# Second half of layer 2's queries and keys projected in step 3; first chunk's scores in step 2; stacking DMAs one ahead

## The chip, the cores and the metric

One Trainium2 chip (trn2), one core of it. The metric is the device time of one execution in microseconds, as the median of several executions. Engines: PE is TensorE (matmuls), DVE VectorE, ACT ScalarE, POOL GpSimd, SP SyncE, which issues every DMA of this kernel.

## What is computed

A transformer of two layers on 1024 tokens of width 256. The change touches only the second layer, which adds a decayed linear attention and a mixture of experts to its input:

```python
x = x + _L0_attn_ref(xn, ...) + _L0_ffn_ref(xn, ...)
xn = _layernorm(x, axis=-1)
x = x + _L1_attn_ref(xn, ...) + _L1_ffn_ref(xn, ...)

# _L1_attn_ref: 16 heads of 16, chunks of T = 128 tokens
h = _rmsnorm(x, qkv_norm_w, eps)
qkv = h @ _weight_quant(qkv_w).T
def step(S, qkv_c):
    qi, ki, vi = qkv_c
    scores = jnp.einsum('bhtd,bhsd,hts->bhts', qi, ki, mask)
    intra = jnp.einsum('bhts,bhsd->bhtd', scores, vi)
    cross = jnp.einsum('bhtd,ht,bhde->bhte', qi, lam_t, S)
    o = scale * (intra + cross)
    kv = jnp.einsum('bhtd,ht,bhte->bhde', ki, lam_rev, vi)
    return (lam_T * S + kv, o)
out = _rmsnorm(_rmsnorm(out, norm_w, 1e-06), proj_norm_w, eps) @ _weight_quant(proj_w).T

# _L1_ffn_ref: router over 32 experts, top 8 merged into G = 8 groups
h = jnp.einsum('th,goh->tgo', x, gu)
act = jax.nn.silu(gate) * up
y = jnp.einsum('tgi,ghi->tgh', act, dn)
out = jnp.einsum('tg,tgh->th', w_tg, y)
```

## The kernel before

All matmuls are in fp32r (or bf16 transposes); where more precision is needed an operand is split into a high and a low part, ScalarE writing the high part from PSUM and VectorE the low one (the difference). The first layer, up to about 583 us, is not touched.

**The second layer** is one list of names, `L1`, an `Order`. It holds a beginning `PRE1` and then the names that `step(i)` gives for i = 1 to 8 (NT = 8 tiles of 128 tokens). Each name is one result in PSUM: TensorE writes the names in this order, each into bank n % 8 of eight, and waits in `free1` until the name that had the bank before has been read. ScalarE (`high1`) and VectorE (`low1`) read the names in the same order, each in order and without passing one over; GpSimd goes through the list too. A name that waits for anything so holds up all later ones on that engine.

The names (a number behind the underscore is the tile or chunk of 128 tokens):
- `QA{b}{c}`, `KA{b}{c}`: queries and keys, 128 features b of half c of the tokens (512), 4 matmuls each, from `projections(c)`. ScalarE and VectorE write them to `stag` (high, low), which holds one half at a time. So for c = 1 ScalarE first waits for `qk_out`, `qk_rest_out` (both spreads of half 0 in DRAM) and `qd_done` (L948 to L951).
- `GU0` to `GU3`: hidden layer of the experts for a tile, 6 matmuls each; silu on ScalarE, product with the weights `w_tg` on VectorE. After `GU3_i` VectorE makes the next tile's weights (`group_weights`: `picked`, `w_tg`).
- `WD0` to `WD2`: transposes of the down weights, once. `AT0`, `AT1`: transposes of the hidden layer. `DN`: the down product, 18 matmuls, which needs AT's and, for tile 0, WD2's low part.
- `KV`: keys and values of a chunk. `SC0` to `SC3`: scores of four heads each, 2 matmuls, from the stacks `st_q`, `st_k`; VectorE multiplies them with the causal decay into `masked`. `OC`: output of the chunk, 32 matmuls (4 more with the state, behind chunk 0), which needs the masked product of SC3. `ST`: the state. `OT`, `PO`: transposes and the output projection.

**Order of step 1 before**, where the change is made: GU0_1, GU1_1, KV_0, AT0_0, AT1_0, WD0, WD1, WD2, QA01, QA11, GU2_1, KA01, KA11, SC0_0, SC1_0, GU3_1, SC2_0, SC3_0, DN_0. Step 2: GU0_2, GU1_2, OC_0, ST_0, KV_1, AT0_1, AT1_1, GU2_2, OT_0 (behind GU2_2), SC0_1, SC1_1, GU3_2, SC2_1, SC3_1, DN_1, PO_0. All later steps are as step 2, the last one shorter.

**SyncE's queue.** Queries and keys go through DRAM (`qk_dram`): `spread(c, rest)` writes one half of half c's tokens in six DMAs of 256 KB, three with the queries once `QA1{c}` has been read by VectorE, three with the keys once `KA1{c}` has been; `spread_done` waits for them. `stack(i)` reads chunk i back in four DMAs of 192 KB into `st_q`, `st_k`, two buffers each (i % 2), so it waits for the scores of chunk i - 2. The order on the queue is the order in the code (L627 to L642): spread(0,0), done, stack(0), stack(1), spread(0,1), done, spread(1,0), spread(1,1), stack(2), done, and then stack(i) and store(i - 3) in turn. SyncE waits in this order too.

**GpSimd** makes the decayed queries `qdT` from `stag` (`decayed(c)`, four operations, L780 and L781) at the name `KA1{c}`; `OC` of chunk 1 on needs them.

Of the kernel before, what the change touches and what calls it, by code (L numbers as in the profile page):

```python
# [74 lines left out]
def transformer_kernel(nc, x, w_k, w_q, w_v, w_o, w_fc, w_proj, qkv_w, qkv_norm_w, proj_w, proj_norm_w, norm_w, decay,  # L75
# [3 lines left out]
    NT, KT = TOK // P, D // P  # L79
# [15 lines left out]
    with ctx:  # L95
# [271 lines left out]
        def attention_round(u):  # L367
            return Round(LAST if isinstance(u, int) else ROUND, banks8 if isinstance(u, int) else banks4, START.n + u * ROUND.n, START.na + u * ROUND.na,
                         START.nd + u * ROUND.nd)
# [25 lines left out]
        def projections(c):  # L395
            return [f"{n}{b}{c}" for n in ("QA", "KA") for b in range(2)]

        def step(i):

            r, late_, down_ = i - 1, [None] * 4, [None] * 3  # L400
            if i == 1:
                late_, down_ = projections(1), ["WD0", "WD1", "WD2"]
            moe = [f"{n}_{i}" if i < NT else None for n in ("GU0", "GU1", "GU2", "GU3")]
            at0, at1, dn = [f"{n}_{i - 1}" for n in ("AT0", "AT1", "DN")]
            oc, st, ot, po = [f"{n}_{r - 1}" if r else None for n in ("OC", "ST", "OT", "PO")]
            kv, s0, s1, s2, s3 = [f"{n}_{r}" for n in ("KV", "SC0", "SC1", "SC2", "SC3")]
            if i < NT:
                names = [moe[0], moe[1], oc, st, kv, at0, at1, *down_, late_[0], late_[1], moe[2], ot, late_[2], late_[3], s0, s1,
                         moe[3], s2, s3, dn, po]
            else:  # L410
                names = [s0, s1, s2, s3, oc, st, kv, at0, at1, f"OC_{r}", ot, dn, po, f"OT_{r}", f"PO_{r}"]
            return [name for name in names if name]

        PRE1 = ["X00", "X10", "X01", "X11", "LG0", "LG1", "RT0", "RT1"] + projections(0) + [f"GU{j}_0" for j in range(4)]
        L1 = Order(PRE1 + [name for i in range(1, NT + 1) for name in step(i)], ACT1, DVE1, 8)
        r1 = Round(L1, banks8, 0, 0, 0)

# [84 lines left out]
        def _(sp):  # L502
# [91 lines left out]
            def stack(i):  # L594

                if i >= 2:
                    sp.wait_ge(r_ready, r1.ready(f"SC3_{i - 2}"))
                else:
                    sp.wait_ge(stacks_zero, 4)

                def heads_of(part, a):
                    return bass.AP(scratch.tensor, scratch.offset + (part * D + a * D1) * 3 * TOK + i * P,
                                   [[TOK, 3 * D1], [2 * D1 * 3 * TOK, HALF], [1, P]])

                for a in range(2):
                    rows_ = slice(64 * a, 64 * a + 3 * D1)
                    sp.dma_start(st_q[i % 2][rows_, :, a, :].bitcast(F32), heads_of(0, a)).then_inc(st_in[i % 2], 16)
                    sp.dma_start(st_k[i % 2][rows_, :, :].bitcast(F32), heads_of(1, a)).then_inc(st_in[i % 2], 16)

            def spread(c, rest):  # L610
                half_ = CH // 2
                for part, copies in enumerate(("hhl", "hlh")):
                    sp.wait_ge(r_dve, r1.read(f"KA1{c}" if part else f"QA1{c}"))
                    for n, which in enumerate(copies):
                        dst = bass.AP(scratch.tensor, scratch.offset + part * D * 3 * TOK + n * TOK + c * CH + rest * half_,
                                      [[3 * TOK, P], [P * 3 * TOK, 2], [1, half_]])
                        src = stag["hl".index(which)][:, 2 * part:2 * part + 2, rest * half_:(rest + 1) * half_].bitcast(F32)
                        sp.dma_start(dst, src).then_inc((qk_out, qk_rest_out)[rest], 16)

            def spread_done(c, rest):  # L620
                sp.wait_ge((qk_out, qk_rest_out)[rest], 96 * (c + 1))

            def store(i):
                sp.wait_ge(r_dve, r1.read(f"PO_{i}"))
                sp.dma_start(out[0].rearrange("(t p) d -> p t d", p=P)[:, i, :], acc[:, i, :]).then_inc(out_done, 16)
# [4 lines left out]
            stack(1)  # L630
            spread(0, 1)
            spread_done(0, 1)
            spread(1, 0)
            spread(1, 1)
            stack(2)
            spread_done(1, 0)
            spread_done(1, 1)
            for i in range(3, NT):
                stack(i)
                store(i - 3)  # L640
            for i in range(NT - 3, NT):
                store(i)  # L642
            sp.wait_ge(out_done, 16 * NT)

# [358 lines left out]
        def _(dve):  # L1003
            n = [0]

            def link(ins, wait=True):
                n[0] += 1
                ins.then_inc(dve_step, 1)
                if wait:
                    dve.wait_ge(dve_step, n[0])  # L1010

            def settle():
                dve.wait_ge(dve_step, n[0])
# [208 lines left out]
            with dve.Fori(0, PAIRS - 1) as u:  # L1222
                r = attention_round(u)
# [9 lines left out]
            u, r = PAIRS - 1, last_round  # L1233
# [121 lines left out]
            def over_experts(v):  # L1355
                return v.rearrange("p (t a) -> p t a", a=1).to_broadcast([P, NT, E])

            def group_weights(i):

                link(nc.vector.tensor_tensor(picked[:], hot[:], sel[:, i:i + 1, :].to_broadcast([P, G, E]), ALU.mult))  # L1360
                link(nc.vector.tensor_reduce(w_tg[:, i, :], picked[:], AX.X, ALU.add))

            def norm_low(k, c):
                dve.wait_ge(n_high, 2 * c + k + 1)
                hi, lo = [t[:, k, c * CH:(c + 1) * CH] for t in nT]
                nc.vector.scalar_tensor_tensor(out=lo, in0=r1.bank(f"X{k}{c}"), scalar=colw[:, k:k + 1], in1=hi.bitcast(F32),
                                               op0=ALU.mult, op1=ALU.subtract).then_inc(n_low, 1)

            for name in L1.names:
                if name in L1.read_by_dve:  # L1370
                    low1(name)
                if name == "X11":
                    for k in range(KT):
                        norm_low(k, 0)
                if name == "RT1":
                    dve.wait_ge(r_dve, r1.read("RT1"))
                    link(nc.vector.tensor_reduce(gs[:, 0, :], lg[:], AX.X, ALU.max))
                    nc.vector.tensor_tensor(lg[:], lg[:], gs[:, 0, :].rearrange("p (t a) -> p t a", a=1).to_broadcast([P, NT, E]),
                                            ALU.subtract).then_inc(sel_done, 1)
                    for k in range(KT):  # L1380
                        norm_low(k, 1)
                    dve.wait_ge(pb_done, 1)
                    for t in range(NT):
                        link(nc.vector.max(top[:, t, :], pb[:, t, :]), False)
                if name == "QA00":
                    settle()
                    for t in range(NT):
                        link(nc.vector.match_replace(lg[:, t, :], top[:, t, :], pb[:, t, :], 0.0), False)
                    link(nc.vector.tensor_reduce(gs[:, 1, :], top[:], AX.X, ALU.add), False)
                if name == "QA10":  # L1390
                    settle()
                    link(nc.vector.reciprocal(gs[:, 2, :], gs[:, 1, :]), False)
                    link(nc.vector.tensor_tensor(sel[:], pb[:], lg[:], ALU.subtract))
                    link(nc.vector.tensor_tensor(sel[:], sel[:], over_experts(gs[:, 2, :]), ALU.mult))
                    dve.wait_ge(hot_done, 1)
                    group_weights(0)
                if name[:3] == "GU3" and name != f"GU3_{NT - 1}":
                    group_weights(int(name[4:]) + 1)
                if name[:2] == "ST":
                    i = int(name[3:])  # L1400
                    dve.wait_ge(r_dve, r1.read(name))
                    dve.wait_ge(state_done, 1 + 2 * i)
                    for b in range(2):
                        nc.vector.scalar_tensor_tensor(out=state[:, b, :], in0=state[:, b, :], scalar=colw[:, 8 + b:9 + b],
                                                       in1=state_new[:, b, :], op0=ALU.mult, op1=ALU.add).then_inc(state_done, 1)
                    dve.wait_ge(state_done, 1 + 2 * (i + 1))
# [447 lines left out]
```

## Time and profile before

| | |
|---|---|
| median of 3 runs | 734.81 us (733.37 to 735.15) |
| profiled execution | 734.97 us, its span 733.2 us |
| TensorE busy | 686.2 us (94%), 4418 matmuls |
| VectorE busy | 519.5 us (71%) |
| ScalarE busy | 379.0 us (52%) |
| GpSimd busy | 196.8 us (27%) |
| DMA queue 1 | 34.15 MB, 18.2% of 16 engines' span |

A page of the profile shows one execution. Its parts are the busy time of each engine, the span in 40 slices, the DMA queues, the chain of work that ended last, the costliest groups of instructions, and the DMA issues. The trace behind it can be asked for the instructions of an engine in order of time (the timeline), for who waited for whom (the waits), and for busy times in a stretch (the windows). "L1742" is a line of the kernel; for TensorE in layer 2, L1433 to L1435 are the experts' matmuls (and DN's), L1715 the projections, L1742 the scores, L1772 OC, L1439 transposes. A row with "x4" merges four instructions; "[1.93 <-DMA ...]" behind a row is the idle time of the engine just before it and what ended it. Matmuls overlap, so the cost of one is read from start to start.

### The profile page before, as it was taken

What the parts mean: (1) busy time and instruction counts of PE and PEld (TensorE: products, weight loads), DVE (VectorE), ACT (ScalarE), POOL (GpSimd) and SP (SyncE); (2) the same over time, 40 slices, a digit from 0 to 9 for tenths busy, and PEclk for the clock granted to TensorE, in tenths of its full rate; (3) what the DMA queues carried; (4) which work ended last, traced back from release to release, by engine and by line L of the source; (5) the groups of instructions that cost most, each with busy time, mean ns of one, the idle gap of its engine ahead of it and who ended that gap; (6) DMA issues with size and microseconds to landing.
All of it is one profiled execution on the core that took longest, in us unless ns stands there. A gap on an engine that the chain in (4) does not pass through costs nothing.

```text
span 733.2 us, 13872 instructions
## 1 busy us (share of the span) xinstructions
PE 686.2 (94%) x4418; PEld 603.9 (82%) x4418; DVE 519.5 (71%) x1164; ACT 379.0 (52%) x832; POOL 196.8 (27%) x305
## 2 busy tenths in 40 slices
PE   3699999999999999999999999999999795899997
PEld 2478888878888888888788888888887774899997
DVE  5776778667876777776677767776767983775774
ACT  3546646563764466455637654664558571322322
POOL 2324202310430133023103411330233382411313
PEclk9779999999999999999999999999999998899999
DMA  8400200010001001000200010010033019854230
GB/s 286 158 1 16 62 1 0 14 61 0 14 19 42 0 14 60 1 0 14 61 0 3 18 54 0 14 32 0 1 80 91 12 46 213 216 89 63 51 51 22
DMA packets 40253, 34.49 MB, mean 47 GB/s; under 512 B 4994, under 2 KB 39074, under 8 KB 39970
## 3 DMA queue, kind: packets, MB, share of 16 engines
q1 hardware_dynamic: 40226, 34.15, 18.2%
q8 instruction: 15, 0.25, 0.2%
q14 instruction: 12, 0.10, 0.0%
HBM read 24.18 MB, written 9.96 MB: 47 GB/s over the span
## 4 chain that ended last, share of the span: by engine, by line
PE 82%; DVE 9%; ACT 3%; issue 2%; DMA 2%; SPq 1%; POOL 1%; DVEq 0%; ACTq 0%
PE gp L1433 11%; PE gp L1435 11%; PE gp L1434 11%; PE tp L1439 9%; PE sc L1488 6%; PE sc L1483 5%; PE sc L1484 5%; PE sc L1772 4%; PE gp L1439 3%; PE tp L1433 3%; PE tp L1435 2%; PE tp L1434 2%; PE tp L1557 2%; DMA qk_scratch<-stagh 1%; PE sc L1486 1%
## 5 line engine op out<-in xcount | busy, mean ns | idle before, releaser
L691 POOL TENSOR_SCALAR prob<-prob,rinv 128x1024 f32<-128x1024 f32 (+7 forms) x128 | 95.9, 751 | 208.2 <-DVE rinv L1130 208.2
L852 ACT ACTIVATE prob<-sc,nmax 128x1024 f32<-128x1024 f32 (+7 forms) x128 | 95.4, 745 | 86.6 <-DVE nmax L1125 86.6
L1125 DVE TENSOR_REDUCE nmax<-sc 128x1 f32<-128x1024 f32 (+7 forms) x128 | 96.5, 754 | 54.9 <-PE sc L1488 53.8
L1439 PE MATMUL tp<-ident,prob 128*128 128x128 f32 x576 | 83.4, 274 | 4.2 <-DVE pT1l L1138 3.5
L1439 PEld LDWEIGHTS tp<-ident,prob 128*128 128x128 f32 x576 | 67.9, 141 | 12.7 <-DVE pT1l L1138 5.4
L861 ACT ACTIVATE pT1h<-tp 128x512 fp32r<-128x512 f32 (+3 forms) x128 | 59.4, 517 | 26.6 <-PE tp L1439 26.6
L1138 DVE TENSOR_TENSOR pT1l<-tp,pT1h 128x512 fp32r<-128x512 f32 (+3 forms) x128 | 69.1, 581 | 2.9 <-ACT pT1h L861 2.5
L1433 PE MATMUL gp<-pT1h,vh 128*128 128x512 f32 (+2 forms) x128 | 50.0, 391 | 0.7
L861 ACT ACTIVATE pT0h<-tp 128x512 fp32r<-128x512 f32 (+1 forms) x64 | 27.4, 439 | 41.2 <-PE tp L1439 40.9
L1434 PE MATMUL gp<-pT1l,vh 128*128 128x512 f32 (+2 forms) x128 | 46.0, 360 | 0.0
L1435 PE MATMUL gp<-pT1h,vl 128*128 128x512 f32 (+2 forms) x128 | 45.9, 359 | 0.0
L1138 DVE TENSOR_TENSOR pT0l<-tp,pT0h 128x512 fp32r<-128x512 f32 (+1 forms) x64 | 30.2, 480 | 15.4 <-ACT pT0h L861 15.4
L1433 PE MATMUL gp<-wT_vh,xnTh 128*128 128x256 f32 x128 | 37.9, 296 | 0.0
L1435 PE MATMUL gp<-wT_vh,xnTl 128*128 128x256 f32 x128 | 36.6, 286 | 0.0
L1434 PE MATMUL gp<-wT_vl,xnTh 128*128 128x256 f32 x128 | 36.6, 286 | 0.0
L712 POOL TENSOR_TENSOR xrow<-xrow,half 128x1 f32<-128x1 f32 x8 | 4.5, 559 | 118.3 <-DVE xrow L1104 118.3
L1483 PE MATMUL sc<-kT1h,qT1h 128*128 128x512 f32 (+4 forms) x96 | 34.7, 362 | 0.0
L1071 DVE TENSOR_TENSOR vl<-gp,vh 128x512 fp32r<-128x512 f32 x32 | 21.8, 681 | 17.5 <-ACT vh L844 17.5
L1483 PE MATMUL sc<-kT0h,qT0h 128*128 128x512 f32 (+4 forms) x96 | 34.1, 356 | 0.0
L1488 PE MATMUL sc<-kT0h,qT0l 128*128 128x512 f32 (+4 forms) x96 | 33.5, 403 | 0.0
L1484 PE MATMUL sc<-kT0l,qT0h 128*128 128x512 f32 (+4 forms) x96 | 33.1, 347 | 0.0
L1488 PE MATMUL sc<-kT1h,qT1l 128*128 128x512 f32 (+4 forms) x96 | 32.9, 397 | 0.0
(500 smaller groups left out, 2063.3 us busy)
## 6 DMA issues: line engine op xcount, KB each, us to landing
qk_scratch<-stagh SPq DMA_DIRECT2D x16, 256.0 KB, 3.3
st_q<-qk_scratch SPq DMA_DIRECT2D x16, 192.0 KB, 5.0
st_k<-qk_scratch SPq DMA_DIRECT2D x16, 192.0 KB, 5.2
raw_q<-in_L_attn_W_Q_dram SPq DMA_DIRECT2D x8, 256.0 KB, 2.8
raw_k<-in_L_attn_W_K_dram SPq DMA_DIRECT2D x8, 256.0 KB, 2.7
raw_v<-in_L_attn_W_V_dram SPq DMA_DIRECT2D x8, 256.0 KB, 3.0
raw_q<-in_L_attn_W_O_dram SPq DMA_DIRECT2D x8, 256.0 KB, 2.6
qk_scratch<-stagl SPq DMA_DIRECT2D x8, 256.0 KB, 3.2
```

The lines of the kernel that those rows point to most:

```text
L691: nc.gpsimd.tensor_scalar(prob[s % 4][:, 0:w], prob[s % 4][:, 0:w], rinv[:, s % 4:s % 4 + 1], 1.0, ALU.mult, ALU.mult).then_inc(pn_done, 1)
L852: nc.scalar.activation(prob_view(prob[s % 4], TILE[s]), score_view(sc[s % 2], TILE[s]), ACT.Exp, bias=nmax[:, s % 4:s % 4 + 1], accum_out= ...
L861: nc.scalar.activation(pT[i // 4][0][:, 4 * b:4 * b + w, q:q + P], tp[(TG[s] + b) % 2][:, 0:w * P].rearrange("p (j q) -> p j q", q=P), ACT ...
L1125: nc.vector.tensor_reduce(nmax[:, s % 4:s % 4 + 1], score_view(sc[s % 2], i), AX.X if i < 4 else AX.XY, ALU.max, negate=True).then_inc(max ...
L1138: nc.vector.tensor_tensor(pT[i // 4][1][:, 4 * b:4 * b + w, q:q + P], tp[(TG[s] + b) % 2][:, 0:w * P].rearrange("p (j q) -> p j q", q=P), ...
L1433: mm(out, lhs[0], rhs[0], start=start, stop=False, **kw)
L1434: mm(out, lhs[0], rhs[1], start=False, stop=False, **kw)
L1435: return mm(out, lhs[1], rhs[0], start=False, stop=stop, **kw)
L1439: last = nc.tensor.transpose(g[:, k * P:(k + 1) * P], b, idn)
L1483: mm(sc[s % 2][:, b, 0:wd], ql[0], kT[a][0][:, k0:k0 + wd], start=True, stop=False)
L1484: mm(sc[s % 2][:, b, 0:wd], ql[0], kT[a][1][:, k0:k0 + wd], start=False, stop=False)
L1488: last = mm(sc[s % 2][:, b, 0:wd], ql[1], kT[a][0][:, k0:k0 + wd], start=False, stop=True)
```

## The change

The four projections of the second half leave step 1 and stand in step 3, behind AT1_2 and around GU2_3 and OT_1. The four scores of chunk 0 leave step 1 and stand in step 2 behind GU1_2; step 2 has an order of its own. In step 1 DN_0 now comes directly behind GU3_1. On SyncE's queue stack(2) and stack(3) come ahead of the spreads of the second half, and the stores follow the stacks by four instead of three. On VectorE the operations that end the routing (`sel`, and `group_weights(0)`) stand behind the low part of KA10 instead of QA10.

```diff
@@ -397,15 +397,18 @@
         def step(i):
 
-            r, late_, down_ = i - 1, [None] * 4, [None] * 3
-            if i == 1:
-                late_, down_ = projections(1), ["WD0", "WD1", "WD2"]
+            r, late_ = i - 1, projections(1) if i == 3 else [None] * 4
             moe = [f"{n}_{i}" if i < NT else None for n in ("GU0", "GU1", "GU2", "GU3")]
             at0, at1, dn = [f"{n}_{i - 1}" for n in ("AT0", "AT1", "DN")]
             oc, st, ot, po = [f"{n}_{r - 1}" if r else None for n in ("OC", "ST", "OT", "PO")]
             kv, s0, s1, s2, s3 = [f"{n}_{r}" for n in ("KV", "SC0", "SC1", "SC2", "SC3")]
-            if i < NT:
-                names = [moe[0], moe[1], oc, st, kv, at0, at1, *down_, late_[0], late_[1], moe[2], ot, late_[2], late_[3], s0, s1,
+            if i == 1:
+                names = [moe[0], moe[1], kv, at0, at1, "WD0", "WD1", "WD2", moe[2], moe[3], dn]
+            elif i == 2:
+                names = [moe[0], moe[1], "SC0_0", "SC1_0", "SC2_0", "SC3_0", at0, at1, moe[2], oc, st, kv, moe[3], s0, s1, ot, dn,
+                         s2, s3, po]
+            elif i < NT:
+                names = [moe[0], moe[1], oc, st, kv, at0, at1, late_[0], late_[1], moe[2], ot, late_[2], late_[3], s0, s1,
                          moe[3], s2, s3, dn, po]
             else:
@@ -630,15 +633,16 @@
             stack(1)
             spread(0, 1)
             spread_done(0, 1)
+            stack(2)
+            stack(3)
             spread(1, 0)
             spread(1, 1)
-            stack(2)
             spread_done(1, 0)
             spread_done(1, 1)
-            for i in range(3, NT):
+            for i in range(4, NT):
                 stack(i)
-                store(i - 3)
-            for i in range(NT - 3, NT):
+                store(i - 4)
+            for i in range(NT - 4, NT):
                 store(i)
             sp.wait_ge(out_done, 16 * NT)
@@ -1387,7 +1391,7 @@
                     link(nc.vector.tensor_reduce(gs[:, 1, :], top[:], AX.X, ALU.add), False)
-                if name == "QA10":
+                if name == "KA10":
                     settle()
                     link(nc.vector.reciprocal(gs[:, 2, :], gs[:, 1, :]), False)
                     link(nc.vector.tensor_tensor(sel[:], pb[:], lg[:], ALU.subtract))
```

## Rows read from the trace of the kernel before

**Rows 1.** Page, TensorE's granted clock in 40 slices of the span
```profile
PEclk9779999999999999999999999999999998899999
```

**Rows 2.** Waits from 590 us on: who, for whom, us, times, longest
```profile
ACT stagh L952 <- DMA qk_scratch<-stagh: 15.0, 1, 15.0
...
PE gp L1742 <- DVE stagl L1285: 7.2, 1, 7.2
```

**Rows 3.** Chain of work that ended last: start us, us, what
```profile
616.60 7.03 DMA qk_scratch<-stagh
623.79 0.69 ACT stagh L952
```

**Rows 4.** Timeline of TensorE: start us, us, instruction, [idle before <-releaser]
```profile
608.10 0.49 PE L1715 MATMUL gp<-nTh,qkvT 128*128 128x512 f32 x1 [0.29 <-DVE actw L1309]
...
615.09 1.10 PE L1742 MATMUL sc<-st_q,st_k 128*128 128x256 f32 x4 [1.93 <-DMA st_k<-qk_scratch]
615.99 0.52 PE L1433 MATMUL sc<-guTh,x2Th 128*128 128x384 f32 x1
...
625.31 1.46 PE L1742 MATMUL gp<-st_q,st_k 128*128 128x256 f32 x4 [7.20 <-DVE stagl L1285]
626.57 0.47 PE L1433 MATMUL tp<-dnTh,aTh 128*128 128x256 f32 x1
...
629.74 0.34 PE L1433 MATMUL tp<-guTh,x2Th 128*128 128x384 f32 x1
```

**Rows 5.** Timeline of TensorE in the undisturbed step 2, and at its end
```profile
638.63 0.72 PE L1742 MATMUL sc<-st_q,st_k 128*128 128x256 f32 x4
639.19 0.34 PE L1433 MATMUL sc<-guTh,x2Th 128*128 128x384 f32 x1
...
640.23 0.40 PE L1742 MATMUL sc<-st_q,st_k 128*128 128x256 f32 x2
...
640.70 0.28 PE L1433 MATMUL gp<-dnTh,aTh 128*128 128x256 f32 x1
...
642.84 0.28 PE L1792 MATMUL tp<-p1T,yTh 128*128 128x256 f32 x1
...
645.22 0.34 PE L1435 MATMUL sc<-guTh,x2Tl 128*128 128x384 f32 x1
```

**Rows 6.** Timeline of VectorE: down weights, masked scores, expert product
```profile
609.70 1.88 DVE L1284 TENSOR_TENSOR dnTl<-sc,dnTh 128x512 fp32r<-128x512 f32 x3
...
639.85 1.28 DVE L1326 TENSOR_TENSOR masked<-sc,causal 128x512 f32<-128x512 f32 x2
...
645.96 0.57 DVE L1309 SCALAR_TENSOR_TENSOR actw<-sc,w_tg,silu 128x96 f32<-128x96 f32 x2 [0.47 <-ACT silu L958]
```

**Rows 7.** One step: us, PE, PEld, DVE, ACT, POOL, PEclk, DMA
```profile
643.30:657.30 14.00, 14.00 (x108) 13.73 (x107) 9.54 (x25) 3.72 (x12) 3.30 (x8) 1.00 0.44 69
```

**Rows 8.** Timeline of the DMA queue of SyncE
```profile
603.87 0.36 SPq L618 DMA_DIRECT2D qk_scratch<-stagh  x1
...
607.53 0.34 SPq L607 DMA_DIRECT2D st_q<-qk_scratch  x1
```

**Rows 9.** Timeline of GpSimd, a queries-with-decay product beside VectorE
```profile
605.42 1.28 POOL L781 TENSOR_TENSOR qdT<-q_sum,qdecay 128x512 f32<-128x512 f32 x1
```

**Rows 10.** Timeline of VectorE at the same time
```profile
605.69 1.29 DVE L1360 TENSOR_TENSOR picked<-hot,sel 128x256 f32<-128x256 f32 x1
```

**Rows 11.** The same operation, all eight: ns min/median/max, first and last start
```profile
L1360 DVE TENSOR_TENSOR picked<-hot,sel x8: 410/413/1290, 601.5 to 697.6; 128x256 f32<-128x256 f32 x8
```

**Rows 12.** Page, DMA issues: what, count, KB each, us to landing
```profile
st_k<-qk_scratch SPq DMA_DIRECT2D x16, 192.0 KB, 5.2
```

**Rows 13.** Timeline of TensorE early in the program
```profile
24.19 0.38 PE L1609 MATMUL gp<-absum,ones 128*128 128x2 f32 x2 [1.52 <-DVE qT0l L1068]
```

**Rows 14.** TensorE in single microseconds: us, busy, PEclk, DMA share, GB/s
```profile
25.00:26.00 1.00, 1.00 (x3) 0.50 1.06 404
...
44.00:45.00 1.00, 1.00 (x6) 0.50 0.00 0
```

## The prediction

> **What bounds the kernel now.** I read the busy times first, then the clock, the waits, the chain, and last the timelines of the stretch that the diff touches. TensorE is busy 94% of the span (the table above), and its clock is full except at the two ends and in its 34th and 35th slices, 605 to 642 us [rows 1]. So it sets the time, and a change can gain only where it stands still or runs slowly. From 590 us on its waits hold one large entry: 7.2 us put down to VectorE's stagl, which itself waits for ScalarE's stagh, which waited 15.0 us for a DMA [rows 2]. The chain goes the same way: the last DMA of a spread, issued at 616.60, lands 7.03 us later, and ScalarE reads QA01 at 623.79 [rows 3].
>
> The code says why. QA01, the second half of the queries, is to be written to stag, which still holds the first half. ScalarE therefore waits (L948 to L951) until both spreads of the first half have landed, qk_out and qk_rest_out. SyncE issues the second of these, spread(0, 1), only behind stack(0) and stack(1). ScalarE is in order, so WD's readers are the last that get by; GU2_1, KA01 and everything else queue behind. TensorE goes on until SC2_0, which needs QA01's bank.
>
> The cost, from the starts of TensorE's instructions. It stands for 1.93 us before SC0_0, until the first stacks are in, and for 7.20 before SC2_0 [rows 4], 9.1 together. It also runs slowly around them. Scores of two pairs took 0.90 us (615.09 to 615.99) where an undisturbed step has 0.56 (638.63 to 639.19); GU3_1 took 2.12 (615.99 until 625.31 less 7.20) where it has 1.21 with its tail (1.04 from 639.19 to 640.23, and 0.17); SC2_0 and SC3_0 took 1.26 against 0.47; DN_0 took 3.17 against 2.14 [rows 4, 5]. The excess is 0.34 + 0.91 + 0.79 + 1.03 = 3.1 us. In all the stretch loses **12.2 us**. After it a whole step shows TensorE busy 14.00 of 14.00 us [rows 7]: nothing is to be had there, and nothing is lost as long as no buffer comes late.
>
> **The projections leave step 1 (the largest term).** QA01, QA11, KA01 and KA11 are 16 matmuls. They are moved, not removed, so their work, about 3.8 us, stays in the sum. Their wait is met in step 3, some 29 us later than now: the spread that ended by 623.79 [rows 3] is long over at 637. Both idle times and the slow stretch behind them go: -12.2.
>
> **What is late next in step 1.** TensorE now has GU2_1, GU3_1 and DN_0 behind WD2. GU2_1 takes bank 0, as QA01 did, so it starts at about 608.1 [rows 4]. Two groups of experts at 1.04 us and the first matmul's extra 0.1 end at 610.4 with the tail [rows 5]. DN_0 needs WD2's low part, the third of three VectorE subtractions that end at 609.70 + 1.88 = 611.58 [rows 6], and nothing ahead of them on VectorE is shortened. DN_0 starts at 611.65: a **new wait of 1.25 us**. Today the projections fill this time. Behind it DN_0 takes 2.14 and ends at 613.9, and GU0_2 and GU1_2 end at 616.0.
>
> **Chunk 0's scores in step 2.** Their DMA must have landed by 616.0; today SC0_0 starts at 615.09, right behind it [rows 4], so even unmoved it would be 0.9 us early. The move of sel's four operations behind KA10 helps: KA00 and KA10 are read some 1.7 us sooner, and the third to sixth DMA of spread(0, 0), issued from 603.87 on [rows 8], can go at about 602.1; stack(0), at 607.53 now, goes 1.3 to 1.7 us earlier. The same operations still end ahead of GU0_0's product, so this reordering costs nothing, and it gains nothing on TensorE either.
>
> OC_0 needs all four masked products. On TensorE four scores (0.96), AT (0.6) and GU2_2 (1.04 and the tail of 0.17) last from 616.0 to 618.75. On VectorE the product of GU1_2 starts 0.74 after its last matmul (645.22 to 645.96 in the trace [rows 5, 6]), so at 616.6, and takes 0.45; four masked products follow at 0.60 a piece, the last at 0.68 (1.28 for two [rows 6]): 617.0 + 1.80 + 0.68 = 619.5. A **second new wait, 0.8 us**. ScalarE is ahead of all this. Queued behind the waiting OC_0 are ST_0, KV_1 and GU3_2, all of TensorE's later work.
>
> **The rest of step 2, and step 3.** Work that comes before OC_0 (AT, GU2_2) was behind it before, so the order of banks differs, but it is the same again from step 4 on: 16 tiles, then 11 and 20 and 20, against 16, 19, 16 and 16, both 67. By the same offsets step 3 starts at 629.3 and ends at 647. Its projections add 2.8 us to VectorE (four at 0.7) to the 9.5 of a step [rows 7], against 17.8 of TensorE. The tightest place is OC_2: VectorE ends SC3_2's mask at about 647.9, TensorE comes at 649.2, 1.3 us later, so it is hidden. If that cover were gone it would cost what exceeds 1.3.
>
> GpSimd's decay of the second queries (four operations of about 1.3 us, one of them in [rows 9]: 1.28) moves to 641 to 646, behind the factor chain of chunk 1, and ends before OC_2's readers want GpSimd. It may meet VectorE's group weights: the one product of hot and sel that lay beside such an operation took 1.29 us [rows 10], where the median of the eight is 0.41 [rows 11]. That would make VectorE 0.9 later, still inside 1.3. The Trainium skill (GPSIMD Engine Reference, section 1, Specifications) says that GpSimd shares its SBUF interfaces with VectorE and contends with operations that have two SBUF inputs. By that rule only this product is stretched and the sum stays as it is; without cover it would add 0.9.
>
> **The DMA queue.** stack(2) and stack(3) now come ahead of spread(1, 0). stack(2) waits for SC3_0 (617) and spread(0, 1), and is wanted in step 3; stack(3) waits for SC3_1, at 629, and is wanted in step 4. Each has over 12 us. The two spreads of the second half wait for KA11's low part, about 644; their nine DMAs still to go are 2.3 MB. From 607.53 to 623.6, with stack(0) and stack(1) among it, the queues moved six such DMAs and eight of 192 KB, 3.1 MB in 16.1 us [rows 3, 8]; at that pace the nine take 12.3 us and end at 656.4. stack(4) then takes 2 us of issue and 5.2 to land [rows 12]: 663.6. At worst the nine alone go as slowly as the six did from 612 on (11.6 us for six, so 17.4) and the stack takes 7.03: 670.4. SC0_4 wants it at 647.1 + 14.0 + 9.3 = 670.4. Hidden by 7 us, and just so at worst. Stores run one tile later; each is a DMA that nobody but the end waits for, and the last four are issued as now. Nothing.
>
> **The sum.** -12.2 + 1.25 + 0.8 = -10.1 us. The profiled execution took 734.97 us (span 733.2, and 1.8 around it), 0.16 above the median of 734.81. So 724.9 by the profile, 724.7 by the median: I say **724.8**. Its own range, from the reading error of a dozen starts (0.1 each) and new waits between half and twice what I give, is 723.8 to 726.8.
>
> **The rivals.**
> (a) The forecast, 64%.
> (b) The clock falls once in the new gaps. Against: waits of 1.25 and 0.8 are shorter than the 1.93 ahead of the slow scores. For: early in the program the clock fell after a wait of 1.52 [rows 13, 14], and the two new ones lie within 9 us. A fall costs what the two slow pieces now cost, 1.25 (0.34 + 0.91) to 1.8 (0.79 + 1.03), at one or both gaps: 726.1 to 728.4, most likely 726.5. 20%.
> (c) Another wait late in step 3 or at SC0_4, by more than its cover: a second full step of contention, or a spread as slow as the first. 1 to 4 us: 726 to 729. 7%.
> (d) Less is given back: WD's subtractions run sooner or the masked products overlap more, so that neither new wait is seen. 734.8 - 12.2 = 722.6 to 723.8. 6%.
> (e) The other side: the clock falls at DN_0's gap at 610 to 612 and stays down, as it does from 25 us to beyond 45 us with but short relief, at 0.50 even where TensorE is busy all the time [rows 14]. Every microsecond of full-speed work then takes two. It eats the gain once 10.1 us of work are done so, at about OC_0's end, and by step 3's start (6.9 us of work up to OC_0, 9.7 behind) the kernel is at 724.8 + 16.6 = 741. Against: with continuous work behind it DN_0 itself is what brought the clock back after 625 us. 2%.
> (f) The wait is only moved, so that nothing changes: spread(0, 1) would have to land after 637, 13 us later than it does. 1%.
>
> The range is to hold (a), (b), most of (c) and the upper part of (d): **723.2 to 728.4**. A measurement of this kernel can tell 0.3%, 2.2 us, from no change. Cases (a) to (d), 97%, are all faster by more; (f) and a sliver of (e) are within; the rest of (e) is slower.
>
> **What would show each step.** Right: no ScalarE wait on a DMA from 600 us on; an idle time of 1.2 us before DN_0's matmuls (L1433, tp<-dnTh), released by dnTl; 0.8 us before OC_0 (L1772), released by VectorE's masked; SC0_0 without a wait on st_k; the clock full throughout 600 to 640; steps of 14.0 us from step 4 on. Wrong: PEclk below 1 near 612 to 620 (b, e), a wait of L1742 on a DMA in step 5, or of L1768 on masked in step 4 (c).

## The result and the profile after

| | before | changed |
|---|---|---|
| median | 734.51 us (733.37 to 735.15, 4 runs) | 727.58 us (727.22 to 728.05, 4 runs) |
| ratio, 95% interval | 1 | 0.9908 (0.9891 to 0.9925) |
| profiled execution, span | 733.2 us | 725.5 us |
| from the first matmul of GU0_0 to the end of the span | 134.7 us | 128.1 us |

The change makes the kernel 6.9 us faster. 724.8 was forecast, within 723.2 to 728.4; so the time is 2.8 us above the forecast, in the range, and the gain two thirds of the 10.1 foretold. The last line of the table is of use further on. The code up to GU0_0 is the same in all kernels here, but GU0_0 begins anywhere from 596.9 to 598.8 us in their profiles. Up to 1.8 us of difference is there by 75 us, behind a stretch where the granted clock, over 20 to 40 us, was 0.67 to 0.81; up to 1 us more comes between 585 and 595 us, where it fell again, in some of them for longer than in others. The stretch from GU0_0 to the end is free of that; the medians are not. For the kernel before it is 733.2 - 598.5. By it the gain is 6.6 us.

The page of the changed kernel, TensorE's busy time and its clock in 40 slices (line numbers are 3 or 4 higher than before from L618 on):

```profile
PE 682.6 (94%) x4418; PEld 601.2 (83%) x4418; DVE 523.3 (72%) x1164; ACT 379.9 (52%) x832; POOL 196.8 (27%) x305
...
PEclk9889999999999999999999999999999999999999
```

The clock's dips of [rows 1] at slices 34 and 35 are gone from the page, as are both waits of [rows 2]. In their place the list of waits (who, for whom, us, times, longest) has:

```profile
PE tp L1443 <- DVE actw L1313: 3.4, 1, 3.4
...
PE sc L1776 <- DVE masked L1330: 0.8, 1, 0.8
```

The second is the one foretold before OC_0: 0.8. The first is not in the prediction. It stands before AT0_0, in the middle of step 1, and is TensorE's largest from 590 us on. The same in TensorE's timeline:

```profile
608.11 0.63 PE L1443 MATMUL tp<-ident,actw 128*128 128x128 f32 x4 [3.41 <-DVE actw L1313]
...
610.82 0.67 PE L1437 MATMUL gp<-guTh,x2Th 128*128 128x384 f32 x1
...
613.83 0.28 PE L1437 MATMUL tp<-dnTh,aTh 128*128 128x256 f32 x1
...
618.08 0.88 PE L1746 MATMUL sc<-st_q,st_k 128*128 128x256 f32 x6
...
621.68 3.81 PE L1776 MATMUL sc<-v_wide,masked 128*128 128x128 f32 x32 [0.78 <-DVE masked L1330]
...
640.06 0.48 PE L1719 MATMUL sc<-nTh,qkvT 128*128 128x512 f32 x1
```

At 608.11 AT0_0 has waited 3.41 us. AT and WD then take 2.71 us until GU2_1 at 610.82, where the kernel before has 2.1. GU2_1 and GU3_1 take 3.01 until DN_0 at 613.83, against 2.08 for two such groups: the clock has fallen behind the gap. DN_0 and the scores of chunk 0 (618.08) wait for nothing, nor does QA01, which now starts in step 3, at 640.06. In all 3.4 + 0.6 + 0.9 = 4.9 us are lost before DN_0, and 0.8 before OC_0 at 621.68. (TensorE also stands for 0.24 us before PO_0, for VectorE's yTl; the sum of the prediction has no such term.) The windows (us, busy and count of PE, PEld, DVE, ACT, POOL, then PEclk, DMA share, GB/s) show the clock, and a later step as full as in [rows 7]:

```profile
608.00:612.00 4.00, 3.89 (x22) 3.88 (x23) 3.93 (x12) 3.36 (x8) 0.75 (x2) 0.66 1.26 147
612.00:616.00 4.00, 4.00 (x29) 4.00 (x28) 3.18 (x9) 0.67 (x2) 0.00 (x0) 0.92 1.26 156
...
656.00:670.00 14.00, 14.00 (x109) 13.74 (x108) 9.60 (x24) 3.71 (x12) 3.28 (x8) 1.00 0.80 132
```

The chain of work that ended last (start us, us, what) tells why AT0_0 came late:

```profile
600.89 2.08 DVE sel L1397
...
602.99 1.49 DVE sel L1398
...
604.51 1.38 DVE picked L1364
...
606.37 1.02 DVE actw L1313 x4
...
608.11 0.63 PE tp L1443 x4
```

It lies on VectorE: sel 2.08, sel 1.49, picked 1.38. In the kernel before these came directly behind QA10 and took 0.37, 0.43 and 0.42; GpSimd's causal select started when they were all but over (VectorE, then GpSimd):

```profile
600.65 0.37 DVE L1393 TENSOR_TENSOR sel<-pb,lg 128x256 f32<-128x256 f32 x1
601.05 0.43 DVE L1394 TENSOR_TENSOR sel<-sel,gs 128x256 f32<-128x256 f32 x1
601.52 0.42 DVE L1360 TENSOR_TENSOR picked<-hot,sel 128x256 f32<-128x256 f32 x1
...
601.81 2.01 POOL L771 TENSOR_SCALAR_AFFINE_SELECT causal<-causal 128x2048 f32<-128x2048 f32 x1 [2.77 <-ACT causal L892]
```

In the changed kernel, VectorE's timeline, and below it GpSimd's:

```profile
600.81 2.15 DVE L1397 TENSOR_TENSOR sel<-pb,lg 128x256 f32<-128x256 f32 x1
602.99 1.48 DVE L1398 TENSOR_TENSOR sel<-sel,gs 128x256 f32<-128x256 f32 x1
604.51 1.37 DVE L1364 TENSOR_TENSOR picked<-hot,sel 128x256 f32<-128x256 f32 x1
...
648.40 0.62 DVE L1364 TENSOR_TENSOR picked<-hot,sel 128x256 f32<-128x256 f32 x1
```

```profile
600.67 2.01 POOL L775 TENSOR_SCALAR_AFFINE_SELECT causal<-causal 128x2048 f32<-128x2048 f32 x1 [2.68 <-ACT causal L896]
...
602.91 1.28 POOL L784 TENSOR_TENSOR q_sum<-stagh,stagl 128x512 f32<-128x512 f32 x1
604.27 1.33 POOL L785 TENSOR_TENSOR qdT<-q_sum,qdecay 128x512 f32<-128x512 f32 x1
...
647.44 1.29 POOL L785 TENSOR_TENSOR qdT<-q_sum,qdecay 128x512 f32<-128x512 f32 x1
```

The three stand beside GpSimd's causal select (600.67 to 602.68), q_sum (to 604.19) and qdT (to 605.60). Each ends 0.28 us behind the GpSimd operation beside it: 602.96, 604.47, 605.88. The stretched product of [rows 9, 10] does the same: 605.42 + 1.28 and 0.28 more is 606.98, its end. The five us that the three operations take, where they need 1.2, make the first expert product 3.8 us late, all but 0.4 of which reaches AT0_0.

### The profile page after: what moved, and what is told of

Read it like the earlier page. It is cut to its first block, busy times and chain, and to the rows that moved or that the text cites. A ratio compares the mean times of both kernels' runs of the same rounds, so it can differ in the third digit from the quotient of the medians.

```text
span 725.5 us, 13873 instructions
## 1 busy us (share of the span) xinstructions
PE 682.6 (94%) x4418; PEld 601.2 (83%) x4418; DVE 523.3 (72%) x1164; ACT 379.9 (52%) x832; POOL 196.8 (27%) x305
## 3 DMA queue, kind: packets, MB, share of 16 engines
q1 hardware_dynamic: 40226, 34.15, 18.3%
## 4 chain that ended last, share of the span: by engine, by line
PE 83%; DVE 10%; ACT 3%; issue 2%; POOL 1%; DMA 0%; DVEq 0%; ACTq 0%
PE gp L1437 11%; PE gp L1439 11%; PE gp L1438 11%; PE tp L1443 9%; PE sc L1492 6%; PE sc L1487 5%; PE sc L1488 5%; PE sc L1776 3%; PE gp L1443 3%; PE tp L1437 3%; PE tp L1439 2%; PE tp L1438 2%; PE tp L1561 2%; PE sc L1490 1%; PE gp L1551 1%
```

## The experiments

The experiments ran on three chips, on which the kernel before has medians of 734.6 to 734.8. Each median is given with its ratio to the kernel before on the same chip (as recorded; the quotient of the two medians can differ from it by 0.1%). Differences between experiments are differences of medians, in part between chips, so the layer 2 stretch stands beside them; "layer 2" is the stretch from GU0_0 to the end in the profiled execution. The kernel before has 134.7, the changed one 128.1.

**One: the routing operations back behind QA10**

```diff
-                if name == "KA10":
+                if name == "QA10":
                     settle()
```

> The changed kernel with one of its parts undone: the operations that end the routing (sel, sel, picked, w_tg) stand behind QA10's low part again, as before. Theory A (contention): in the changed kernel sel, sel and picked took 2.15, 1.48 and 1.37 us where they took 0.37, 0.43 and 0.42, because 1.3 us later they lie beside GpSimd's causal select and q_sum, qdT; this makes the expert product late, TensorE waits 3.41 us before AT0_0, and its clock falls behind the gap (1.5 us more on AT, WD, GU2_1 and GU3_1). Undone, both go (4.9) and DN_0's wait of 1.25 us comes in their place: 723.9 us, 725.4 if the clock falls once. sel takes about 0.4 each and AT0_0 waits for nothing. Theory B (the place of these operations costs nothing, as the prediction had it; the wait has another cause, such as ScalarE's table load or the later DMA): 727.6 us as the changed kernel, the wait before AT0_0 stays.

Measured 723.98 us (723.56 to 725.19), ratio 0.984 (0.9826 to 0.9855), layer 2 124.9. Its waits, and the routing operations (ns min/median/max, first and last start):

```profile
PE tp L1437 <- DVE dnTl L1288: 1.2, 1, 1.2
...
PE sc L1776 <- DVE masked L1330: 0.8, 1, 0.8
```

```profile
L1364 DVE TENSOR_TENSOR picked<-hot,sel x8: 415/416/1279, 600.3 to 686.6; 128x256 f32<-128x256 f32 x8
L1397 DVE TENSOR_TENSOR sel<-pb,lg x1: 370/370/370, 599.4 to 599.4; 128x256 f32<-128x256 f32 x1
L1398 DVE TENSOR_TENSOR sel<-sel,gs x1: 425/425/425, 599.8 to 599.8; 128x256 f32<-128x256 f32 x1
```

The wait before AT0_0 is gone, the sels take 0.37 and 0.43, and DN_0 now waits 1.2 us, OC_0 0.8, the two that the prediction gives as 1.25 and 0.8. The clock does not fall in either. The second picked, at 604.48, still takes 1.28: it ends 0.28 behind a qdT (604.20 to 605.48), and GU2_1 waits 0.28 us for what follows it. So the reordering of the routing costs the changed kernel 3.6 us of the median, 3.2 of layer 2. Theory B is out. Layer 2 is 9.8 us shorter than before, where the whole sum said 10.1.

**Two: that reordering alone, in the kernel before**

```diff
-                if name == "QA10":
+                if name == "KA10":
                     settle()
```

> The kernel before with only the routing operations moved behind KA10's low part. Theory A: the three are stretched as in the changed kernel and TensorE waits some 3.4 us before AT0_0, but here this lies in front of the wait for the spread, which ends by the DMA's time and not by TensorE's; the spread's keys go out about 1.3 us sooner, so the time is 733.0 to 734.5, no slower than before. Theory B' (a stretched stage is paid wherever it stands): 734.5 + 3.4 = 738 us. Theory B (no stretch): 733.2 us and sel at 0.4.

Measured 733.67 us (732.57 to 735.04, 11 runs), ratio 0.9984 (0.9972 to 0.9997), layer 2 134.3.

```profile
PE gp L1742 <- DVE stagl L1285: 4.5, 1, 4.5
...
PE tp L1439 <- DVE actw L1309: 3.4, 1, 3.4
```

The same 3.4 us before AT0_0, and the wait before SC2_0 shrinks from 7.2 to 4.5; that before SC0_0 is gone. A loss in front of a wait that a DMA ends is taken out of that wait. This is why the part looks free in the old kernel, and is not once the big wait is removed.

**Three: GpSimd out of the way, the routing left where the change put it** (the causal select, the memset of the state and the decay of the first queries go behind KV_0)

```diff
-            pool.wait_ge(masks_done, 4)
-            nc.gpsimd.affine_select(out=causal[:], ...).then_inc(prep_done, 1)
-            nc.gpsimd.memset(state[:], 0.0).then_inc(state_done, 1)
+            def make_causal():
...
-                if name in ("KA10", "KA11"):
-                    decayed(int(name[3]))
+                if name == "KA11":
+                    decayed(1)
                 if name[:2] == "KV":
                     widen(int(name[3:]))
+                    if name == "KV_0":
+                        make_causal()
+                        decayed(0)
```

> The changed kernel, the routing operations left behind KA10, but GpSimd's causal select, the clearing of the state and the decay of the first queries put behind its copy for KV_0, some 5 us later, so that GpSimd is idle while VectorE makes sel. Theory A: sel, sel and picked take 0.37 to 0.43 though they stand where the change put them, the next picked (1.29 in the kernel before) 0.41 too, AT0_0 waits for nothing, and the time is 723.0 to 724.0 us. Theory C (the cause is the place itself, by ScalarE's activity or the DMA writes beside it): sel stays above 1 us and the time at 727 to 728 us.

Measured 722.81 us (722.57 to 724.24), ratio 0.9827 (0.9812 to 0.9841), layer 2 124.1.

```profile
PE tp L1441 <- DVE dnTl L1292: 0.9, 1, 0.9
...
PE sc L1780 <- DVE masked L1334: 0.8, 1, 0.8
```

```profile
L1368 DVE TENSOR_TENSOR picked<-hot,sel x8: 414/420/659, 602.7 to 686.9; 128x256 f32<-128x256 f32 x8
L1401 DVE TENSOR_TENSOR sel<-pb,lg x1: 376/376/376, 601.9 to 601.9; 128x256 f32<-128x256 f32 x1
L1402 DVE TENSOR_TENSOR sel<-sel,gs x1: 425/425/425, 602.3 to 602.3; 128x256 f32<-128x256 f32 x1
```

VectorE's order is the changed kernel's; only GpSimd's work has moved, and sel takes 0.38 and 0.43. Theory C is out. The median is just under the range expected. Against the first experiment DN_0 waits 0.3 us less and the 0.28 us before GU2_1 is gone, since the second picked is short too (0.41).

**Four: SyncE's order as before**

```diff
-            stack(2)
-            stack(3)
             spread(1, 0)
             spread(1, 1)
+            stack(2)
+            stack(3)
```

> The changed kernel with SyncE's order as before: the spreads of the second half ahead of stack(2) and stack(3). Theory A (the queue part is needed by the later projections): the spreads now wait for step 3's projections and stack(2), behind them in order, is issued at about 652.6 and lands at about 659, while SC0_2 wants it at 645.2; a wait of L1746 on st_k of 13 to 15 us and a slow clock behind it: 741 to 744 us. Rival (the queue part is without effect, since stack(2) would be in time anyway): 727.6 us.

Measured 745.91 us (2 runs), ratio 1.0137 (1.0119 to 1.0156), layer 2 146.9.

```profile
PE sc L1746 <- DMA st_k<-qk_scratch: 15.8, 1, 15.8
```

This is 18.3 us above the changed kernel, and 1.9 above the upper end of what was expected; the wait itself is 15.8, and behind it the granted clock fell (0.94 on average from 660 to 720 us, against 1.00 in the changed kernel). Without the queue's part the change as a whole would be a loss of 1.4% instead of a gain.

**Five: both cures at once** (the diffs of one and three together)

> Both cures at once: the routing operations back behind QA10, and GpSimd's causal select and first decay behind its copy for KV_0. Theory A (the loss is only the meeting of VectorE's operations with two SBUF inputs and GpSimd's): each cure alone removes the same loss (724.0 and 722.8 us measured), so both together give no more than the second alone: 722.8, range 722.4 to 723.8; the picked that still took 1.28 us with the first cure alone takes 0.41. Rival (each removes a part of its own): 719.5 to 721 us.

Measured 723.34 us (722.96 to 723.83), ratio 0.9847 (0.9831 to 0.9863), layer 2 124.1, the same as with the second cure alone. It is one loss, curable from either side.

**Six: chunk 0's scores left in step 1** (and step 2 in its old order; with the first experiment's cure)

```diff
-                names = [moe[0], moe[1], kv, at0, at1, "WD0", "WD1", "WD2", moe[2], moe[3], dn]
+                names = [moe[0], moe[1], kv, at0, at1, "WD0", "WD1", "WD2", moe[2], s0, s1, moe[3], s2, s3, dn]
             elif i == 2:
-                names = [moe[0], moe[1], "SC0_0", "SC1_0", "SC2_0", "SC3_0", at0, at1, moe[2], oc, st, kv, moe[3], s0, s1, ot, dn,
-                         s2, s3, po]
+                names = [moe[0], moe[1], oc, st, kv, at0, at1, moe[2], ot, s0, s1, moe[3], s2, s3, dn, po]
```

> The changed kernel with the routing operations back behind QA10 (724.0 us) and with chunk 0's scores left in step 1, around GU3_1; the projections stay in step 3. Theory A (the scores' move is needed as well): TensorE comes to SC0_0 at 608 where the first stacks land at about 614, a wait of L1746 on a DMA of 5 to 6 us, the clock falls behind it (1 to 2 us), and the waits before DN_0 and OC_0 (2.0 together) go: 728 to 730 us. Rival (only the projections mattered; the scores' wait of 1.93 is as before): 724 to 726 us.

Measured 728.65 us (728.30 to 730.92), ratio 0.9916 (0.9898 to 0.9935), layer 2 130.4.

```profile
PE gp L1745 <- DMA st_k<-qk_scratch: 5.6, 1, 5.6
```

A wait of 5.6 us for the stacks comes in the place of the two new ones. Beside the projections' move, that of the scores with the new order of step 2 is worth 4.7 us of the median, 5.5 of layer 2.

**Seven: DN_0 moved into its gap** (on the third experiment's kernel)

```diff
-                names = [..., "WD2", moe[2], moe[3], dn]
+                names = [..., "WD2", moe[2], moe[3]]
             elif i == 2:
-                names = [moe[0], moe[1], "SC0_0", ...
+                names = [moe[0], moe[1], "DN_0", "SC0_0", ...
```

> The kernel with GpSimd's work put later (722.8 us), and DN_0 moved from the end of step 1 to behind GU1_2, so that the experts' matmuls of tile 2 fill the time in which VectorE makes WD2's low part. Theory A (the two waits that the prediction named, 1.25 before DN_0 and 0.8 before OC_0, are real and TensorE alone sets the time): the first, measured 0.94, goes, the second shrinks since the product of GU1_2 is done sooner: 721.3 us, range 720.8 to 722.2. Rival (VectorE is the bound of this stretch, so that the wait only moves to OC_0): 722.6 to 723 us.

Measured 723.32 us (721.10 to 723.98), ratio 0.9839 (0.9819 to 0.9859), layer 2 123.4.

```profile
PE sc L1750 <- DMA st_k<-qk_scratch: 0.8, 1, 0.8
...
PE sc L1780 <- DVE masked L1334: 0.2, 1, 0.2
```

The median lies above both ranges expected, but the five runs spread over 2.9 us, so it can't be told from the third experiment's 722.81. In the profile the 0.94 before DN_0 has turned into 0.8 before SC0_0, for the stacks; OC_0's wait went from 0.75 to 0.2. Neither theory named that: not VectorE but the DMA was next.

**Eight: the causal select cut into four**

```diff
-            nc.gpsimd.affine_select(out=causal[:], in_=causal[:], ...).then_inc(prep_done, 1)
+            for k in range(4):
+                part = causal[:, k * H1 // 4:(k + 1) * H1 // 4, :]
+                last = nc.gpsimd.affine_select(out=part, in_=part, ...)
+            last.then_inc(prep_done, 1)
```

> The changed kernel (727.6 us), GpSimd's causal select of 2.01 us cut into four of about 0.5 us each, same work in the same place. Theory A1 (a VectorE operation with two SBUF inputs stands until the GpSimd operation that is running has ended, then takes its own time): the first sel, 2.15 us, takes 0.5 to 1.0, the second under 1, the three together 2.0 to 3.5 instead of 5.0, TensorE's wait before AT0_0 is 1 to 2 us shorter or gone: 724 to 726.3 us. Theory A2 (the two engines share a port by the byte, and both get slower in proportion): the stretch is the same in total, and the time 727.6 us.

Measured 725.24 us (724.79 to 726.14), ratio 0.9869 (0.9851 to 0.9888), layer 2 125.8. The two sels, and the four selects, merged (start us, us):

```profile
L1400 DVE TENSOR_TENSOR sel<-pb,lg x1: 768/768/768, 602.0 to 602.0; 128x256 f32<-128x256 f32 x1
L1401 DVE TENSOR_TENSOR sel<-sel,gs x1: 735/735/735, 602.8 to 602.8; 128x256 f32<-128x256 f32 x1
```

```profile
601.85 2.95 POOL L777 TENSOR_SCALAR_AFFINE_SELECT causal<-causal 128x512 f32<-128x512 f32 x4 [2.79 <-ACT causal L899]
```

The same elements in smaller instructions give VectorE its turn between them: sel 0.77 and 0.74, picked 0.74 too, in place of 2.15, 1.48, 1.37. So it is not a share of bandwidth, which would have left the total; a VectorE operation stands until the one GpSimd operation is over. The four selects took 2.95 us together instead of 2.01: the first 0.64, each of the other three 0.81. Each of these three started 0.32 us before the VectorE operation in front of it had ended, so about 0.17 us of each may be its own wait for VectorE; the rest is what four instructions take more than one.

**Nine: both waits filled** (on the third experiment's kernel, with the seventh's first edit)

```diff
-                names = [moe[0], moe[1], "SC0_0", "SC1_0", "SC2_0", "SC3_0", at0, at1, moe[2], oc, st, kv, moe[3], s0, s1, ot, dn,
-                         s2, s3, po]
+                names = [moe[0], moe[1], "DN_0", at0, at1, "SC0_0", "SC1_0", "SC2_0", "SC3_0", moe[2], moe[3], oc, st, kv, s0, s1, ot, dn,
+                         s2, s3, po]
```

> The kernel with GpSimd's work put later (722.8 us) and steps 1 and 2 ordered so that each wait of TensorE is filled: DN_0, AT0_1 and AT1_1 behind GU1_2 and ahead of chunk 0's scores, GU3_2 ahead of OC_0. Moving DN_0 alone turned its wait (0.94) into one for the first stacks (0.82), which land at about 615, while OC_0's went from 0.75 to 0.2. Theory A (only these waits are left and TensorE bounds the rest): AT fills most of the wait for the stacks and GU3_2 that before OC_0; of the 1.7 us of waits 1.2 to 1.7 go: median 721.3 us (720.8 to 722.3), and from GU0_0 to the end 122.4 to 122.9 us against 124.1. Rival (VectorE is the bound here, so that the waits come back at OC_0 or later): 722.5 to 723.3 us.

Measured 722.05 us (720.34 to 722.90), ratio 0.9827 (0.9811 to 0.9842), layer 2 122.5.

```profile
PE sc L1750 <- DMA st_k<-qk_scratch: 0.5, 1, 0.5
...
PE sc L1780 <- DVE masked L1334: 0.2, 1, 0.2
```

In the profile two waits of 0.7 us in all stand where the third experiment has 1.7, and layer 2 is 1.6 us shorter. The ratio to the kernel before is that of the third experiment to the fourth digit, with an interval of 0.3%. Both beat the changed kernel by about 5 us; which of the two is better these runs leave open.

**Ten: only the decay put later, the select left**

```diff
-                if name in ("KA10", "KA11"):
-                    decayed(int(name[3]))
+                if name == "KA11":
+                    decayed(1)
                 if name[:2] == "KV":
                     widen(int(name[3:]))
+                    if name == "KV_0":
+                        decayed(0)
```

> The changed kernel with only the first decay (q_sum, qdT) put behind GpSimd's copy for KV_0; the causal select stays where it was, beside the first sel. Theory A1 (each VectorE operation with two SBUF inputs waits for the GpSimd operation then running, and no more): the first sel takes 2.1 us as in the changed kernel, the second and picked 0.42; VectorE's chain up to WD2 is 1.8 us longer than with both put later (722.8 us), so 724.2 to 724.8 us. Theory A2 (the loss is the decay's, which has two inputs itself; the select with one is harmless): sel takes 0.4 and the time is 722.8 us.

Measured 724.88 us (724.75 to 725.28), ratio 0.9869 (0.9854 to 0.9884), layer 2 125.8.

```profile
L1399 DVE TENSOR_TENSOR sel<-pb,lg x1: 2131/2131/2131, 601.2 to 601.2; 128x256 f32<-128x256 f32 x1
L1400 DVE TENSOR_TENSOR sel<-sel,gs x1: 426/426/426, 603.3 to 603.3; 128x256 f32<-128x256 f32 x1
```

The select, with one input, holds VectorE's sel as long as before, and the other two are free. The median is at the upper end of what was expected. Layer 2 is 1.7 us longer than with all of it moved: one GpSimd operation, one hold of 1.75.

## Why the prediction was right, and where it was not

**The bound and the loss of 12.2 us: right.** Both waits and the slow stretch behind them are gone. In the first experiment layer 2 is 9.8 us shorter, against a sum of 10.1; the 0.24 before PO_0, which the sum lacks, is most of the rest.

**The new waits: right in kind and size.** 1.25 before DN_0 was measured at 1.24, and 0.8 before OC_0 at 0.79, in the first experiment, where nothing else disturbs. Filling them, on the third experiment's kernel, is worth 1.6 us in the profile of the ninth, and nothing that its median shows.

**The step that failed** is this one: "The same operations still end ahead of GU0_0's product, so this reordering costs nothing, and it gains nothing on TensorE either." Counted from GU0_0, they ended 5.1 us later and that product started 3.8 us later. So a term of the sum was put at nothing that measured 3.2 to 3.6 us. The prediction moved four VectorE operations by 1.3 us and looked at VectorE's and SyncE's queue; it didn't lay GpSimd's timeline beside the new place. The row for the price stood in it: [rows 10], a product of 1.29 us beside GpSimd, was used for group weights in step 3, where it did no harm (picked took 0.62 at 648.40, beside the last operation of the decay, 647.44 to 648.73), and not for the three operations that the diff itself moves. The Trainium skill (GPSIMD Engine Reference, section 1, Specifications) has VectorE's operations with two SBUF inputs contend with GpSimd. From it the prediction drew that "only this product is stretched"; by that rule sel, sel and picked were to be stretched too, and the trace agrees: 2.15, 1.48 and 1.37 us against 0.37 to 0.43. Its cost here is 3.6 us (727.58 - 723.98) of the median and 3.2 of layer 2 (128.1 - 124.9). The stretch's part is made up of 4.9 (the gap and the clock) less the two waits of the first experiment that it covers, 1.24 before DN_0 and 0.28 before GU2_1; that gives 3.4, and the 0.2 left over is about what the slower starts behind those two waits take.

**The rivals.** (b) gave a time of 726.1 to 728.4 and so came close to what was measured, for another reason: the clock fell, once, but behind a gap of 3.4 us that it didn't foresee, and not behind the two new ones of 1.2 and 0.8. Its price was well read: the fall cost 0.6 + 0.9 = 1.5, where (b) has 1.25 to 1.8. (c), (e) and (f) didn't happen; (d) needs both new waits to be missing, which they are not where the late routing isn't in front of them.

**The number: in the range by luck.** The forecast's own range ended at 726.8, and 727.6 is above it. The stated range reached to 728.4 for the sake of (b) and (c), and what filled it was a loss that no case names.

**The queues: nothing waits, as said, though one start was off.** No wait for a DMA is left in layer 2 of the changed kernel. On SyncE's queue

```profile
600.97 0.49 SPq L621 DMA_DIRECT2D qk_scratch<-stagh  x1
...
605.50 0.34 SPq L610 DMA_DIRECT2D st_q<-qk_scratch  x1
...
655.20 0.32 SPq L610 DMA_DIRECT2D st_q<-qk_scratch  x1
```

the keys of spread(0, 0) go at 600.97, 3.6 us after GU0_0 starts where they went 5.3 after; but stack(0) is only 0.9 us earlier by that measure, not 1.3 to 1.7, since the six DMAs of the spread now follow each other closely. stack(4) goes at 655.20, 57.8 us after GU0_0 starts, where 656.4, or 57.9 after, was said; this is two errors that cancel. The nine DMAs begin 4.0 us later than said by that measure (646.86), and take 8.3 us instead of 12.3. SC0_4 doesn't wait. The fourth experiment shows what it is worth that stack(2) and stack(3) stand ahead of the spreads: 18 us.

## What to carry to other kernels

When a diff moves an operation by a microsecond, lay the timelines of all engines side by side at the new place: it may now meet work that it missed before. Let no VectorE operation with two SBUF inputs that is on the path start beside a long GpSimd one; move or cut the GpSimd work, or the operation. A part that is free in front of a large wait has to be priced again when the same change removes that wait: the reordering measured -1.1 us in the old kernel (second experiment) and +3.6 in the changed one (first).

## What the runs showed of the hardware

- A VectorE operation with two SBUF inputs (sel, picked: 128x256 f32) that starts while a GpSimd operation (of one input or two) runs ends 0.28 us behind it, if its own time doesn't end later, and costs up to the whole of it: 2.15 for 0.37. The GpSimd operation that was first keeps its time (2.01, 1.28, 1.33 us). VectorE operations with an input in PSUM kept theirs: in the first experiment two stagl took 1.41 us beside the select.
- The clock of TensorE fell behind gaps of 1.93 and 3.41 us; waits of 1.24 and 0.79, eight microseconds apart (first experiment), and of 1.40, 1.08 and 0.79 (tenth) left it full, while early in the program it fell behind one of 1.52 [rows 13, 14]. These few cases give no threshold.
